# Group records of ten bytes, their areas zeroed from another queue and later

**Trace summary.** The page is one execution under the profiler, slowest core; times in us unless marked ns, Lnnn a source line. Parts: engine busy times, 40 slices in busy tenths (PEclk is TensorE's granted clock), DMA queues, the critical chain, the costliest instruction groups (busy, mean ns, idle before and its releaser), DMA issues.

```text
span 13356.7 us, 249717 instructions
## 1 busy us (share of the span) xinstructions
PE 5261.5 (39%) x79518; PEld 4408.0 (33%) x79519; DVE 8848.4 (66%) x10842; ACT 2458.2 (18%) x6330; POOL 6181.9 (46%) x6129
## 2 busy tenths in 40 slices
PE   0003333233465656555656565659222222222222
PEld 0003233232344544454445444542222222222221
DVE  2208999999898998899889998984333333333333
ACT  0000000000464136413651266112000000000000
POOL 4202223233674037502760177000777777777776
PEclk9855566565657975698569855985555555555555
DMA  9992111110577867786778777865000000000001
GB/s 278 293 264 57 48 45 53 40 53 20 198 264 276 301 230 263 270 295 235 263 265 301 243 262 256 306 241 205 7 7 7 7 7 7 7 7 7 7 7 8
DMA packets 782359, 1973.09 MB, mean 148 GB/s; under 512 B 190135, under 2 KB 467089, under 8 KB 781937
## 3 DMA queue, kind: packets, MB, share of 16 engines
q1 hardware_dynamic: 342800, 1236.56, 28.4%
q0 software_dynamic: 267184, 499.62, 11.8%
q10 hardware_dynamic: 172210, 234.42, 6.9%
HBM read 1089.71 MB, written 880.12 MB: 147 GB/s over the span
## 4 chain that ended last, share of the span: by engine, by line
DVE 28%; POOL 20%; issue 16%; DMA 12%; PE 11%; ACTq 8%; DVEq 3%; ACT 2%; POOLq 0%; SPq 0%
POOL arena L772 19%; DVE arena L1156 7%; ACTq L1292 7%; DMA edge_feature_rows<-arena,staged_to 6%; PE ps L1533 5%; DMA arena<-group_source_rows 4%; DVE arena L978 3%; DVE arena L980 3%; DVE arena L916 2%; DVEq L1168 2%; DVE arena L1145 2%; ACT arena L1341 2%; DMA arena<-node_relation_table,arena 2%; PE ps L1548 1%; PE ps L1549 1%
## 5 line engine op out<-in xcount | busy, mean ns | idle before, releaser
L772 POOL DMA_INDIRECT arena<-node_relation_table,arena x3180 | 3014.6, 948 | 1964.0 <-issue 1964.0
L1145 DVE TENSOR_SCALAR arena<-arena,pcol 128x3968 bf16<-128x3968 uint8 x572 | 2485.1, 4344 | 276.0 <-DMA arena<-group_source_rows 149.5
L760 POOL DMA_INDIRECT edge_feature_rows<-arena,staged_to x2288 | 2206.5, 964 | 815.7 <-issue 500.3
L1518 PE MATMUL ps<-arena 128*128 x18304 | 1687.1, 273 | 1221.2 <-ACT arena L1341 791.5
L1586 PE MATMUL ps<-arena 128*128 128x32 bf16 x19080 | 926.2, 194 | 3071.7 <-issue 2484.3
L1156 DVE TENSOR_TENSOR arena<-iota_h,block_dst 128x4096 bf16<-128x4096 bf16 x888 | 2030.7, 2287 | 134.9 <-issue 102.2
L1586 PEld LDWEIGHTS ps<-arena 128*128 128x128 bf16 x19080 | 838.8, 108 | 3159.9 <-issue 3158.9
L1518 PEld LDWEIGHTS ps<-arena 128*128 128x128 bf16 x18304 | 1370.4, 134 | 1538.3 <-issue 1532.3
L1533 PE MATMUL ps<-arena 128*128 128x98 bf16 x28416 | 1440.6, 207 | 1025.3 <-DVE arena L1156 939.5
L1341 ACT CAST arena<-ps 128x784 bf16<-128x784 f32 x2288 | 1840.9, 816 | 0.0
L1250 DVE COPY arena<-arena 128x15 int32 x212 | 40.4, 190 | 2677.4 <-DMA arena<-node_relation_table,arena 2677.4
(11 more groups left out here) (264 smaller groups left out, 5277.9 us busy)
## 6 DMA issues: line engine op xcount, KB each, us to landing
arena<-edge_feature_rows SPq DMA_DIRECT2D x888, 784.0 KB, 4.5
arena<-group_source_rows SPq DMA_DIRECT2D x572, 512.0 KB
group_records<-zero_row ACTq DMA_DIRECT2D x12, 19003.5 KB, 175.1
edge_feature_rows<-zero_row SPq DMA_DIRECT2D x25, 3920.0 KB
node_relation_table<-arena SPq DMA_DIRECT2D x98, 765.0 KB, 3.4
arena<-node_relation_table,arena POOLq DMA_INDIRECT x3180, 2.3
edge_feature_rows<-arena,staged_to POOLq DMA_INDIRECT x2288
arena<-in_edge_attr SPq DMA_DIRECT2D x25, 1000.0 KB, 13.6
```

The lines of the kernel that those rows point to most:

```text
L760: pool.indirect_dma_start(edge_rows, bass.IndirectOffsetOnAxis(ap=staged_to[:, par, j:j + 1], axis=0), got[:, par, j, :], None).then_inc(s ...
L772: pool.indirect_dma_start(rows2[:, h, u, :], None, tab2, bass.IndirectOffsetOnAxis(ap=staged[:, h, u:u + 1], axis=0)).then_inc(s_rows[h], 16)
L1145: v.tensor_scalar(oh_src[:, par, 0:most, 0:P], rows[:, 0:most, :], pcol1[:, 0:1], None, ALU.is_equal)
L1518: last = pe.matmul(ps[:, 2 * j + e // 4, e % 4 * FW:(e % 4 + 1) * FW], oh_src[:, par, j * GE + e, 0:P], xb[:, bass.ds(wins[j], 1), :].rear ...
```

**Timings so far.**

- time, median of 2 runs: 13351.83 us (13341.24 to 13362.42)
- profiled execution: 13358.62 us, span 13356.7 us
- VectorE busy: 8848.4 us (66%)
- GpSimd busy: 6181.9 us (46%)
- TensorE busy: 5261.5 us (39%), granted clock 0.64 of full
- ScalarE busy: 2458.2 us (18%)
- zeroing of the group records: 12 transfers of 19003.5 KB

**Reference program.**

```python
def _gcn_layer(nodes, senders, receivers, update_fn):
    n = update_fn(nodes)
    ones = jnp.ones(senders.shape[0], dtype=n.dtype)
    sender_deg = segment_sum(ones, senders, N)
    receiver_deg = segment_sum(ones, receivers, N)
    n = n * rsqrt(maximum(sender_deg, 1.0))[:, None]
    n = segment_sum(n[senders], receivers, N)
    return n * rsqrt(maximum(receiver_deg, 1.0))[:, None]

def gnn(n):                        # x: 12500 x 16, hidden 32
    n = _gcn_layer(n, src, dst, lambda x: relu(x @ W_in + b_in))
    n = _gcn_layer(n, src, dst, lambda x: relu(x @ W_h0 + b_h0))
    n = _gcn_layer(n, src, dst, lambda x: relu(x @ W_h1 + b_h1))
    return _gcn_layer(n, src, dst, lambda x: x @ W_out + b_out)

def relational(h):                 # 90 relations, 400000 edges sorted by dst
    e = concatenate([h[src] @ Ws.T, edge_attr @ Ws.T, h[dst] @ Ws.T], axis=1) @ Wa.T
    msg = einsum('ei,eio->eo', h[src], W_rel[edge_type]) * e
    return segment_sum(msg, dst, N)

x = layernorm(x + gnn(x))
return layernorm(x + relational(x))
```

**Change tried.** A group record becomes ten bytes, eight source numbers and the row number in two bytes, where it was nine floats. VectorE writes the row numbers ahead of the batches, after waiting for the stacked relation weights, and takes them apart and masks them behind the gather; GpSimd's iota is gone. An area has 64000 rows instead of 65536. The zeroing leaves ScalarE's queue: SyncE issues it in ten parts, each behind the load of one of the first ten batches.

```diff
--- before.py
+++ after.py
@@ -29,8 +29,8 @@
 SLOTS = SETS * GE
 BUFS = 6
 BIG = 8388608.0
-WSHIFT = 65536.0
-AREA = 65536
+AREA = 64000
+WSHIFT = float(AREA)
 
 
 def ceil_div(a, b):
@@ -73,16 +73,16 @@
     NB = NSUP + WINDOWS - 1
     FW = 98
     ROWG = GE * FW
-    RAWF = GE + 1
-    FILL_G = 41
-    FILLS = 12
+    RAWF = GE + 2
+    FILL_G = 150
+    FILLS = 10
     FILL_R = (WINDOWS * AREA + NREAL) // (P * FILLS * FILL_G)
     assert FILL_R * FILL_G * FILLS * P == WINDOWS * AREA + NREAL
     assert E == P * CHUNKS and CHUNKS == PIECE * PIECES and PIECES % 2 == 1 and CHUNKS == CP * CQ
     assert S * P <= 256 and S * SPANS <= ACC_BANKS * WB and D == DO == 16 and ACC_BANKS <= 7 and WINDOWS <= P and R * DO == 3 * 480 and WINDOWS % 2 == 0
     assert CHUNKS == NSUP * SUP and PIECE == BSUP * SUP and NSUP == BSUP * PIECES and SUP == BATCH
     assert (SUP * P + WINDOWS * (GE - 1)) // GE <= NGRP and SLOTS == 32 and GE == 8 and SETS == 4
-    assert MOST_GROUPS + P <= AREA == WSHIFT and NREAL % P == 0 and TT * P * P <= AREA + NREAL and WSHIFT * (WINDOWS + 1) < BIG and TT * P < 1024 and NB <= 2 * P and NB % BUFS == 0
+    assert MOST_GROUPS + P <= AREA and AREA % P == 0 and NREAL < 65536 and 2 * NSUP < 256 and NGRP == 512 and NREAL % P == 0 and TT * P * P <= AREA + NREAL and WSHIFT * (WINDOWS + 1) < BIG and TT * P < 1024 and NB <= 2 * P and NB % BUFS == 0
 
     tab2 = nc.dram_tensor("node_relation_table", (P * WINDOWS * R, ROW2), F32).ap()
     rec = nc.dram_tensor("edge_records", (E, 4), F32).ap()
@@ -92,7 +92,7 @@
     wrel_dram = nc.dram_tensor("relation_weights", (D * R, DO), F32).ap()
 
     SPARE = WINDOWS * AREA
-    group_raw = nc.dram_tensor("group_records", (SPARE + NREAL, RAWF), F32).ap()
+    group_raw = nc.dram_tensor("group_records", (SPARE + NREAL, RAWF), U8).ap()
     lo_rows = nc.dram_tensor("group_source_rows", (TT * P, GE * P), U8).ap()
     edge_rows = nc.dram_tensor("edge_feature_rows", (NREAL + T1 * P, ROWG), BF16).ap()
 
@@ -239,20 +239,23 @@
         seg_mask = carve(BSUP * WINDOWS)
         g_inv = carve(BSUP * SETS).rearrange("p (s a) -> p s a", s=BSUP)
         g_val = carve(BSUP * SETS).rearrange("p (s a) -> p s a", s=BSUP)
+        g_row_i = carve(SETS, I32)
+        g_row_lo = carve(SETS, I32)
+        g_row_hi = carve(SETS, I32)
         g_far = carve(BSUP * SETS).rearrange("p (s a) -> p s a", s=BSUP)
 
 
         area(AT_C, AT_C + C_W)
-        raw = carve(NSUP * SETS * RAWF).rearrange("p (s a f) -> p s a f", s=NSUP, a=SETS)
+        raw = carve(NSUP * SETS * RAWF, U8).rearrange("p (s a f) -> p s a f", s=NSUP, a=SETS)
         dst2 = carve(NSUP * 2 * SLOTS, BF16).rearrange("p (s v) -> p s v", s=NSUP)
         place_i = carve(NSUP * SETS, I32)
 
 
         area(AT_ACC, AT_DST)
         lo_sb = carve(TT * GE * P, U8).rearrange("p (a k g) -> p a k g", a=TT, k=GE)
-        turned_raw = carve(TT * P * RAWF).rearrange("p (a g f) -> p a g f", a=TT, g=P)
-        kept_i = carve(TT * P, I32).rearrange("p (a g) -> p a g", a=TT)
-        mask_i = carve(TT * P, I32).rearrange("p (a g) -> p a g", a=TT)
+        turned_raw = carve(TT * P * RAWF, U8).rearrange("p (a g f) -> p a g f", a=TT, g=P)
+        kept = carve(TT * P).rearrange("p (a g) -> p a g", a=TT)
+        row_no = carve(TT * P).rearrange("p (a g) -> p a g", a=TT)
         spare = carve(TT * P).rearrange("p (a g) -> p a g", a=TT)
         not_kept = carve(TT * P).rearrange("p (a g) -> p a g", a=TT)
         set_left = carve(WINDOWS)
@@ -574,7 +577,23 @@
                 sp.dma_start(zero_rows_view[:, bass.ds((i * 2 + h) * ZR, ZR), :],
                              zero_row[:, None, :].to_broadcast((P, ZR, ROWG))).then_inc(s_zero_rows, 16)
 
-            batches(sp, span_records)
+
+            fill = group_raw.rearrange("(p q r g) f -> p q (r g f)", p=P, q=FILLS, g=FILL_G)
+            fill = fill.rearrange("p q (r n) -> p q r n", r=FILL_R)
+            zeros = zero_row[:, :].bitcast(U8)[:, 0:FILL_G * RAWF]
+
+            def records_and_fill(i, h):
+                span_records(i, h)
+                sp.dma_start(fill[:, bass.ds(i * 2 + h, 1), :, :].rearrange("p q r n -> p (q r) n"),
+                             zeros[:, None, :].to_broadcast((P, FILL_R, FILL_G * RAWF))).then_inc(s_fill, 16)
+
+            with sp.Fori(0, FILLS // 2) as i:
+                for h in HALVES:
+                    records_and_fill(i, h)
+            with sp.Fori(FILLS // 2, PIECES // 2) as i:
+                for h in HALVES:
+                    span_records(i, h)
+            span_records(PIECES // 2, 0)
 
             sp.dma_start(first[0:CP, :], rec.rearrange("(p q r) f -> p q r f", q=CQ, r=P)[:, :, 0, 1]
                          ).then_inc(s_key_st, 16)
@@ -713,10 +732,6 @@
                     pool.wait_ge(s_srt_out, k * 16 + 16)
                     pool.sem_inc(s_srt_free, 1)
 
-            pool.wait_ge(s_stack, 16 * 6)
-            pool.iota(raw[:, :, :, GE], [[NGRP, NSUP], [1, SETS]], base=0, channel_multiplier=SETS,
-                      allow_small_or_imprecise_dtypes=True).then_inc(s_pool, 1)
-            pool.wait_ge(s_pool, 5)
             pool.wait_ge(s_fill, 16 * FILLS)
             for s in range(NSUP):
                 if s % BSUP == 0:
@@ -902,6 +917,16 @@
             link(v.memset(seg_mask, 1.0))
             for s in range(BSUP):
                 link(v.memset(seg_mask[:, s * WINDOWS:s * WINDOWS + 1], 0.0))
+
+
+            v.wait_ge(s_stack, 16 * 6)
+            link(v.tensor_copy(g_row_i, giota[:, :]))
+            link(v.tensor_scalar(g_row_lo, g_row_i, 255, None, ALU.bitwise_and))
+            link(v.tensor_scalar(g_row_hi, g_row_i, 8, None, ALU.logical_shift_right))
+            v.tensor_copy(raw[:, :, :, GE], g_row_lo[:, None, :].to_broadcast((P, NSUP, SETS)))
+            v.scalar_tensor_tensor(out=raw[:, :, :, GE + 1], in0=iota[:, 0:NSUP, None].to_broadcast((P, NSUP, SETS)),
+                                   scalar=2.0, in1=g_row_hi[:, None, :].to_broadcast((P, NSUP, SETS)),
+                                   op0=ALU.mult, op1=ALU.add)
 
             c0 = state["n"]
             TB = BSUP * 2
@@ -1025,10 +1050,9 @@
             v.tensor_tensor(set_at_i, set_at, pair_no[:, 0:TT], ALU.add).then_inc(s_place, 1)
             link(v.scalar_tensor_tensor(out=set_rest, in0=pair_no[:, 0:TT], scalar=float(-P), in1=set_rest,
                                         op0=ALU.mult, op1=ALU.add))
-            link(v.tensor_tensor(kept_i, set_rest[:, :, None].to_broadcast((P, TT, P)),
+            link(v.tensor_tensor(kept, set_rest[:, :, None].to_broadcast((P, TT, P)),
                                  iota[:, None, :].to_broadcast((P, TT, P)), ALU.is_gt))
-            link(v.tensor_scalar(mask_i, kept_i, -1.0, None, ALU.mult))
-            link(v.tensor_scalar(not_kept, kept_i, -1.0, 1.0, ALU.mult, ALU.add))
+            link(v.tensor_scalar(not_kept, kept, -1.0, 1.0, ALU.mult, ALU.add))
             v.wait_ge(s_spare, 1)
             link(v.tensor_tensor(spare, spare, not_kept, ALU.mult))
 
@@ -1088,11 +1112,12 @@
             v.tensor_copy(span_t[:, :], ps[0:BLOCKS, 6, 0:P]).then_inc(s_wt, 1)
 
             v.wait_ge(s_turn_ld, 16 * TT)
-            turned_bits = turned_raw.bitcast(I32)
-            link(v.tensor_tensor(turned_bits, turned_bits, mask_i[:, :, :, None].to_broadcast((P, TT, P, RAWF)),
-                                 ALU.bitwise_and))
-            v.tensor_tensor(turned_raw[:, :, :, GE], turned_raw[:, :, :, GE], spare, ALU.add).then_inc(s_masked, 1)
-            v.tensor_copy(lo_sb, turned_raw[:, :, :, 0:GE].rearrange("p a g k -> p a k g")).then_inc(s_lo, 1)
+            link(v.scalar_tensor_tensor(out=row_no, in0=turned_raw[:, :, :, GE + 1], scalar=256.0,
+                                        in1=turned_raw[:, :, :, GE], op0=ALU.mult, op1=ALU.add))
+            link(v.tensor_tensor(row_no, row_no, kept, ALU.mult))
+            v.tensor_tensor(row_no, row_no, spare, ALU.add).then_inc(s_masked, 1)
+            v.tensor_tensor(lo_sb, turned_raw[:, :, :, 0:GE].rearrange("p a g k -> p a k g"),
+                            kept[:, :, None, :].to_broadcast((P, TT, GE, P)), ALU.mult).then_inc(s_lo, 1)
             v.wait_ge(s_dest_ps, 1)
             v.tensor_copy(dest_i[:, 0:4 * P], ps[:, 0, 0:4 * P])
             v.tensor_copy(dest_i[:, 4 * P:TT * P], ps[:, 7, 0:(TT - 4) * P]).then_inc(s_dest, 1)
@@ -1285,12 +1310,6 @@
                     act.dma_start(blockdiag[H * q:H * q + k, l, H * q:H * q + n], w).then_inc(s_bd, 16)
                 act.dma_start(bias[:, l, 0:n], b.rearrange("(a n) -> a n", a=1).to_broadcast((P, n))).then_inc(s_bd, 16)
             act.wait_ge(s_x0, 1)
-
-            fill = group_raw.rearrange("(p q r g) f -> p q r (g f)", p=P, q=FILLS, g=FILL_G)
-            zeros = zero_row[:, :].bitcast(F32)[:, 0:FILL_G * RAWF]
-            for q in range(FILLS):
-                act.dma_start(fill[:, q, :, :], zeros[:, None, :].to_broadcast((P, FILL_R, FILL_G * RAWF))
-                              ).then_inc(s_fill, 16)
```

(2 more changed lines are left out.)

**Effect.** Run time went down by 4.9%.

| | before | after |
|---|---|---|
| time, median | 13351.83 us | 12701.13 us (12700.07 to 12702.19) |
| profiled span | 13356.7 us | 12700.3 us |

The ratio is 0.9513, 95% interval [0.9472, 0.9554]: 650.7 us less by the medians, 656.4 us by the spans of the two traces.

What follows compares the result with a forecast made beforehand. The first stretch was taken as bound by ScalarE's queue, issuing zeroing until about 1030 us, and by full DMA engines. Savings of 486, 155 and about 30 us, small costs hidden or offset, net about 670: 12680 us, range 12600 to 12770.

Steps and rivals of the forecast that it cites:

- The two large terms: Before the first batch: 486 us of TensorE waiting for ScalarE fall away, and faster loading of edge pieces saves 155 us.
- The third term: Before the first batch: relation weights waited 33.5 us and first records 13.6 us under DMA load; about 30 us goes.
- ScalarE's wait: Before ScalarE's first copy of ranks: its queue issues zeroing until about 1030 us; TensorE's 486 us wait falls away.
- The pieces beside an idle DMA: Loading edges before the batches: a pair falls from 38.5 to about 26 us, 155 us over 12.5 pairs.
- The relation weights and first records: Loads ahead of the first batch, waiting 33.5 and 13.6 us beside the zeroing: about 30 us of this goes.
- VectorE's new wait: Before the first batch: waiting for the stacked weights, landed at 537 us, costs 5 to 10 us.
- The zeroing among the batches: In the batches: some 6.3 MB each, 25 us of transfer in a 92 us batch, should hide behind VectorE.
- The scatters: Group scatters start near the ninth batch, some 170 waiting; at 1.3 us each they catch up in about 300 us.
- The masking: Behind the gather: masking that took 6.1 us gets some 5 us shorter.
- The later stages: From the gather on, nothing changed is on the path; TensorE's granted clock may differ, most of the range upward.

**Why the prediction was right.**

The prediction was 12680 us, range 12600 to 12770; measured were 12701.13 us. The two large terms, the end of ScalarE's wait and the faster pieces of edges, and their causes were right. The third term, the loads behind the pieces, gave nothing, and the others made up for part of it: by the traces the gain was 656 us where about 670 were predicted, 8 and 6 us more from the two large terms, 20 to 25 less from the third, 7 less for a zeroing that was to cost nothing, and 3 more from the masking.

**The main cause** is that ScalarE's queue no longer has to take 234 MB before ScalarE does its first copy. In the kernel before it issued the zeroing until 943 us and the two loads of x that stood behind it until 1029 us, while VectorE had been at its first batch since 524 us and stood still with TensorE:

```profile
291.04 651.77 ACTq L1292 DMA_DIRECT2D group_records<-zero_row  x8
942.84 75.35 ACTq L1294 DMA_DIRECT2D x<-in_x  x1
1018.23 10.88 ACTq L1296 DMA_DIRECT2D x<-in_x  x1
1029.31 1.28 ACT L1304 ACT_TABLE_LOAD   x1 [1029.17 <-issue]
```

Both halves of the change remove this wait, each alone: with 36-byte records and only the place changed the kernel took 12795.50 us, with ten-byte records in the old place 12828.88 us, against 13501.19 us for the kernel before on that chip. And with ten-byte records in the old place and zeros added until the queue held the old number of bytes again, it took 13482.41 us. The two gains of 706 and 672 us do not add, since they are in the main the same wait; on another chip, both together gained 705 of 13421 us.

**ScalarE's wait**, predicted at 486 us: 494.4 us measured. Right, and the largest term. The prediction put all of the queue's time down to the zeroing; 86 us of it were the two loads of x, slow because of the zeroing ahead of them.

**The pieces beside an idle DMA**, predicted at 155 us from 26 us a pair: VectorE left the pieces 161.3 us sooner, at 25.4 us a pair. The loaded waits of 15 and 9 us were read from the trace; the unloaded ones of 7 and 3.5 us were an estimate for which the prediction names no row, and they measured 7.4 and 2.4 us. With 36-byte records, four parts of the zeroing left at the start of ScalarE's queue and eight moved, ScalarE was never late, yet VectorE left the pieces at 492.6 us instead of 334.5 us with all twelve moved: the slowing of the pieces is a cost of its own, 158 us on that chip for four of the twelve parts.

**The relation weights and first records**, predicted to give 30 us, less 5 to 10 us for VectorE's new wait: nothing came of it. From the end of the pieces to the first batch VectorE took 29.0 us before and 29.3 us after. This step is the one that was wrong, by 20 to 25 us. GpSimd's wait for the weights did fall from 33.5 to 8.6 us, but before the change VectorE did not wait for these weights at all: a wait off the path was counted as a gain. On the path was only VectorE's wait of 13.6 us for the first records. With 36-byte records and only the place of the zeroing changed it fell to 0.9 us, and the stretch to 18.2 us. The change takes these 11 us back itself, with the new wait for the stacked weights (8.7 us) and with the writing of the row numbers (3.3 us), which the prediction gave no price: with ten-byte records the stretch was 29.4 us on the same chip.

**The zeroing among the batches** was to hide, and nearly did: the batches took 7.3 us longer in all, and 7.6 us longer on another chip than with ten-byte records zeroed in the old place. The DMA view of the kernel after, 360 to 1050 us (issues, KB each, us to landing), shows why loads come in time: a record load lands in 4.9 us.

```profile
group_records<-zero_row SPq DMA_DIRECT2D x9, 6187.5 KB, 37.5
edge_feature_rows<-zero_row SPq DMA_DIRECT2D x9, 3920.0 KB
arena<-edge_records SPq DMA_DIRECT2D x9, 250.0 KB, 4.9
```

The stretches with zeroing, with scatters catching up, and with neither (start:end, length, busy times of PE, PEld, DVE, ACT, POOL, granted clock, DMA share, GB/s):

```profile
360.00:1050.00 690.00, 230.63 (x3875) 220.33 (x3875) 663.88 (x678) 29.32 (x114) 0.00 (x0) 0.62 0.53 151
1050.00:1740.00 690.00, 217.31 (x3564) 208.46 (x3565) 672.90 (x669) 28.37 (x113) 405.20 (x280) 0.59 0.15 45
1740.00:2430.00 690.00, 235.69 (x3940) 226.48 (x3937) 672.86 (x684) 30.30 (x120) 210.60 (x160) 0.60 0.16 51
```

VectorE is busy 663.9 of 690 us in the first and 672.9 in both others. TensorE's waits between 375 and 1050 us, and then from 1050 to 2660 us (us in total, times, longest), show where it goes:

```profile
PE ps L1464 <- DVE arena L1019: 382.6, 35, 48.5
PE ps L1448 <- DVE arena L941: 40.0, 7, 5.8
PE ps L1450 <- issue: 8.9, 8, 2.1
PE ps L1448 <- issue: 7.0, 4, 2.1
```
```profile
PE ps L1464 <- DVE arena L1019: 1002.4, 89, 49.9
PE ps L1448 <- DVE arena L941: 97.2, 17, 5.8
```

For 15.9 us in 12 pauses of 0.4 to 2.1 us TensorE stood still for nothing that the trace names, only while the zeroing ran. VectorE's waits for TensorE and ScalarE, 15.1 us over the batches of the kernel after, were 7.0 us before (beside the one long wait). In this trace the pauses come three to a pass of the loop, which is two batches long, and stand at the same matmuls in each pass (one of the three at 567.5, 751.8 and 937.6 us), so they hang on a place in the program as well as on the zeroing. On another chip the kernel after has 12 of them again, 17.7 us, and ten-byte records zeroed in the old place have none. What they are the trace does not tell. How thin the margin is shows with 36-byte records in the new place: 19.5 MB a batch instead of 6.3, a record load then lands after 96 us, and the batches lost 96.6 us. So the two parts of the change do add in this: small records make the late zeroing nearly free, the late place makes the early pieces free.

**The scatters** began at 1050 us, when the last part had landed, in the eighth batch where about the ninth was predicted. The prediction had them catch up in about 300 us, at 1.3 us each; they took about 400, until about 1450 us, as only 56 ran in the first 100 us, 1.8 us each. That is still long before the last batch, and nothing came of it. Records of ten bytes scatter at the price of those of 36 bytes: 1049 and 1048 ns at the median.

**The masking** gave 8.2 us where 5 were predicted: the widest operation went from 9.3 to 5.9 us, and the 6.1 us masking of all words turned into three operations of 0.8 to 0.9 us on the row numbers.

**The later stages** did not move: 9968.6 and 9968.5 us, both at granted clock 0.64. The room left upward for a different clock was not needed.

The Trainium skill, DMA: Bandwidth & Descriptors, section Issuing engines are not separate DMA queues, says that transfers of all issuing engines interleave on the same 16 DMA engines. The trace agrees: GpSimd waited 264.0 us for the loads of the pieces, which SyncE issues, while ScalarE's zeroing ran, and 108.8 us without it. The same section of the Trainium skill says that issuing from several engines saves only the sequencer's time to initiate, "which is usually small relative to the DMA itself". Here it was not small: the twelve transfers held ScalarE from 13 to 943 us, 0.5 us for the first and 73 to 98 us for each of the others, 19.5 MB apiece, with the DMA engines full in all that time, and the measurement decides. The Trainium skill, Perfetto Trace Analysis, section DMA Instruction — HWDGE (DVE, Sync), has the issuing sequencer free for its next instruction only once all descriptors of the DMA are generated. The trace agrees in that ScalarE's first operation of its own began 0.2 us after the last issue had ended, at 1029.3 us; what held the sequencer inside the issues no run shows.

**What to carry to other kernels.**

Large transfers issued one behind another can cost their issuing engine the time that they take to move: the first 19.5 MB were issued in 0.5 us, each later part held ScalarE for 73 to 98 us, and parts of 6.3 MB, one to a batch, held SyncE for only 5 to 11 us. So before putting a bulk write of zeros in an engine's queue, ask when that engine has its first real work. Look for the earliest wait that ends on "issue" of an engine that the page calls idle: here ScalarE, at 18% busy, cost 494 us. Cut the bytes first and then place them where another engine is the limit and the DMA has room; either alone gave most of the gain here, and only both left less than 10 us of cost.

**What was not expected of the hardware.**

- The rate at which the initial zeros are written differed between the chips: the first four parts of 19.5 MB took 278 us to issue on the first chip and 313 us on the second, and the first copy of ranks came at 1030.6 and at 1161.4 us, each time with 234 MB of zeros in the queue, while the stages behind the masking agreed within 7 us in 9970. What makes the difference no run shows.
- Short transfers queued behind a full queue are slow as well: the two loads of x, 781 KB together, held ScalarE for 123 us behind four parts of 19.5 MB that had taken 313 us to issue.
- TensorE paused twelve times, for up to 2.1 us, while the DMA share was high (0.53 on average), for nothing that the trace names; with the DMA engines full through twelve batches, 23 such pauses of up to 3 us cost 44.5 us. That they need the zeroing among the batches is shown, since they are gone when only its place is changed; that the load on the DMA engines is what stretches them is argued and not shown.
